# Where value buffers are cleared, the order of one DMA queue, and rows with a gap in a three-layer attention kernel

**Trace summary.** How to read it: one execution, slowest core, us unless ns; L and a number is a source line. 1 busy time by engine, 2 the same in 40 slices (tenths; PEclk the granted TensorE clock), 3 DMA queues, 4 the chain that set the end, 5 groups by cost and what they waited for, 6 DMA issues and landing times.

```text
span 142.4 us, 2956 instructions; the slowest of 8 cores (138.9 to 143.5 us)
## 1 busy us (share of the span) xinstructions
PE 122.0 (86%) x885; PEld 80.1 (56%) x895; DVE 109.2 (77%) x319; ACT 93.0 (65%) x192; POOL 83.8 (59%) x183
## 2 busy tenths in 40 slices
PE   3795499967968797799889999999998999899992
PEld 1253254534535565566557888547775566677771
DVE  1649978999999999999999974593896997850501
ACT  2233048667659696888879977379786877846160
POOL 2259105777768687879959863448155766940400
PEclk9999959999999999999999999999999999999999
DMA  3899200000000000000000000000000000000011
GB/s 75 212 142 303 72 0 0 2 0 5 0 0 5 0 5 0 0 2 5 0 0 0 5 0 2 0 2 7 0 0 0 5 0 0 0 5 0 0 37 37
DMA packets 3629, 3.30 MB, mean 23 GB/s; under 512 B 491, under 2 KB 2847, under 8 KB 3615
## 3 DMA queue, kind: packets, MB, share of 16 engines
q1 hardware_dynamic: 3039, 2.52, 6.1%
q10 hardware_dynamic: 576, 0.61, 3.0%
HBM read 2.86 MB, written 0.26 MB: 22 GB/s over the span
## 4 chain that ended last, share of the span: by engine, by line
PE 38%; DVE 35%; issue 12%; POOL 5%; ACT 3%; DVEq 0%; POOLq 0%
PE probsT L1453 7%; PE scores_or_hidden L1423 5%; DVE exp L1190 5%; DVE inv_sums_dw L1180 5%; DVE sums L1164 4%; PE prelude L1522 4%; DVE neg_max L1132 4%; PE probsT L1460 4%; PE out L1484 4%; DVE low_qk L1093 3%; PE scores_or_hidden L1501 3%; POOL exp L1011 3%; DVE normed L1084 2%; PE prelude L1388 2%; PE prelude L1377 2%
## 5 line engine op out<-in xcount | busy, mean ns | idle before, releaser
L1011 POOL TENSOR_SCALAR exp<-exp,inv_sums_dw 128x77 f32<-128x77 f32 (+1 forms) x96 | 32.9, 361 | 7.9 <-DVE inv_sums_dw L1180 3.6
L1003 POOL TENSOR_TENSOR half_sums<-exp 128x312 f32<-128x312 f32 (+1 forms) x24 | 23.6, 987 | 17.2 <-ACT exp L1305 11.8
L1453 PE MATMUL probsT<-ident,exp 128*77 128x128 f32 (+1 forms) x192 | 29.0, 279 | 2.7 <-issue 1.1
L1453 PEld LDWEIGHTS probsT<-ident,exp 128*77 128x77 f32 (+1 forms) x192 | 21.6, 145 | 9.7 <-issue 5.7
L1460 PE MATMUL probsT<-zeros,identb 128*128 128x512 bf16 x63 | 20.5, 431 | 3.3 <-DVE head_of_channel L1032 2.3
L1325 ACT ACTIVATE z_intT<-probsT,flip_c 128x512 bf16<-128x512 f32 (+1 forms) x32 | 21.5, 679 | 2.6 <-PE probsT L1453 2.5
L1132 DVE TENSOR_REDUCE neg_max<-scores_or_hidden 128x8 f32<-128x616 f32 (+1 forms) x24 | 22.2, 926 | 0.8 <-PE scores_or_hidden L1423 0.7
L1315 ACT ACTIVATE exp<-exp,inv_sums_dw 128x77 f32<-128x77 f32 (+1 forms) x56 | 17.1, 361 | 4.0 <-DVE inv_sums_dw L1180 2.3
L1423 PE MATMUL scores_or_hidden<-k_by_head,q 32*128 32x308 f32 (+2 forms) x64 | 12.1, 411 | 5.1 <-DVE k_by_head L1106 3.5
L1305 ACT ACTIVATE exp<-scores_or_hidden,c_scores 128x1024 f32<-128x1024 f32 (+1 forms) x16 | 15.1, 942 | 2.0 <-PE scores_or_hidden L1436 2.0
L1436 PE MATMUL scores_or_hidden<-neg_max_parts,identb 128*128 128x512 bf16 (+1 forms) x64 | 13.9, 339 | 1.8 <-DVE neg_max_parts L1146 1.7
(11 more groups left out here) (88 smaller groups left out, 223.2 us busy)
## 6 DMA issues: line engine op xcount, KB each, us to landing
w_att<-in_w_att SPq DMA_DIRECT2D x2, 256.0 KB, 9.9
ff_w<-in_ff_w SPq DMA_DIRECT2D x1, 512.0 KB, 9.9
mlp_w<-in_mlp_w SPq DMA_DIRECT2D x2, 256.0 KB, 9.3
rows<-in_rows ACTq DMA_DIRECT2D x1, 320.0 KB, 8.4
x<-in_x SPq DMA_DIRECT2D x2, 128.0 KB, 3.3
w_att<-in_w_att ACTq DMA_DIRECT2D x1, 256.0 KB, 5.3
ff_w<-in_ff_w SPq DMA_DIRECT2D x1, 256.0 KB, 11.7
out_x<-x SPq DMA_DIRECT2D x2, 128.0 KB, 1.8
```

The source lines that it names most:

```text
L1003: pool.tensor_tensor(halves[:, u.k % 2, :, 0:ne // 2], e[:, :, 0:ne // 2], e[:, :, ne // 2:ne], ALU.add).then_inc(s_half, 1)
L1011: last = pool.tensor_scalar(e, e, rr[:, u.k % 2, h:h + 1], rounding(u), ALU.mult, ALU.add)
L1453: last = pe.transpose(pT[0:u.keys, h * P:(h + 1) * P], E[u.layer > 0][:, u.k % RING, h, 0:u.keys], ident[:, :])
```

**Old kernel.**

| | us |
|---|---|
| time, median of 3 (lowest to highest) | 147.01 (145.46 to 147.60) |
| span of the slowest core in the profile (of all 8: 138.9 to 143.5) | 142.4 (page) |
| PE busy | 122.0 (86%) |
| DVE (VectorE) busy | 109.2 (77%) |
| ACT (ScalarE) busy | 93.0 (65%) |
| POOL (GpSimd) busy | 83.8 (59%) |
| chain that ended last, by engine | PE 38%, DVE 35%, issue 12%, POOL 5%, ACT 3% |

**Computes.**

```python
def _attn(x, ctx, wq, wk, wv, wo, bo, dq, dk, dv, dw):        # 16 heads of 8
    q, k, v = heads(x @ wq), heads(ctx @ wk), heads(ctx @ wv)
    sim = einsum('bhid,bhjd->bhij', _fq(q, dq, 128.0, 8), _fq(k, dk, 128.0, 8)) * SCALE
    attn = softmax(sim)
    out = einsum('bhij,bhjd->bhid', _fq(attn, dw, 0.0, 8), _fq(v, dv, 128.0, 8))
    return merge(out) @ wo + bo
h1 = _ln(x);  x = _attn(h1, h1, ...) + x
h2 = _ln(x);  x = _attn(h2, context, ...) + x
a, g = split(_ln(x) @ ff_w1 + ff_b1);  x = a * gelu(g) @ ff_w2 + ff_b2 + x
# second block: float attention of _ln(x) over _ln(context), then x + gelu(_ln(x) @ W1 + b1) @ W2 + b2
```

**Patch.** GpSimd's `zeros` step goes. The quantised value buffers 0 and 1 are cleared by VectorE ahead of its first statistics, value buffer 2 and a padding column by GpSimd behind its constants. The first attention weights are issued first on ScalarE's queue, and the semaphores of columns and deltas are parted. The negated maxima and inverse sums are stored as two rows of 4 with a gap, in a tile of three rows of 5; the operations on them take 3 x 4 elements in place of 8 (high part, scale) or 2 x 4 (low part).

```diff
 POOL_ORDER = """rstd a1.0 a1.2
-zeros 0
 bias a1.0
-zeros 1 2
 half 0 1
...
-        nm = sb("neg_max", [P, 2, HU])
-        mhl = sb("neg_max_parts", [P, 2, 2, HU], BF16)
+        nm = sb("neg_max", [P, 2, 3, 5])
+        mhl = sb("neg_max_parts", [P, 2, 2, 12], BF16)
...
-        ri = sb("inv_sums", [P, 2, HU])
-        rr = sb("inv_sums_dw", [P, 2, HU])
+        ri = sb("inv_sums", [P, 2, 3, 5])
+        rr = sb("inv_sums_dw", [P, 2, 12])
...
             pool.memset(full[:, :], PMAX).then_inc(s_zero, 1)
+            pool.memset(E[1][:, :, :, M:M + 1], 0.0).then_inc(s_zero, 1)
+            pool.memset(vbd[2][:, :, :].rearrange("j q e -> j (q e)"), 0.0).then_inc(s_zero, 1)
...
-            def zeros(n):
-                zeroed = vbd[n][:, :, :].rearrange("j q e -> j (q e)")
-                pool.memset(zeroed if n == 2 else zeroed.bitcast(F32), 0.0).then_inc(s_zero, 1)
-                if n == 1:
-                    pool.memset(E[1][:, :, :, M:M + 1], 0.0).then_inc(s_zero, 1)
...
                               AX.XY, ALU.add).then_inc(s_const, 1)
+            for n in range(2):
+                dve.memset(vbd[n][:, :, :].rearrange("j q e -> j (q e)").bitcast(F32), 0.0).then_inc(s_vzero, 1)
+            dve.memset(nm[:, :, :, :], 0.0)
+            dve.memset(ri[:, :, :, :], 0.0)
...
-                dve.tensor_reduce(nm[:, u.k % 2, :].rearrange("p (b h) -> p b h", b=2),
+                dve.tensor_reduce(nm[:, u.k % 2, 0:2, 0:QH],
...
-                dve.tensor_scalar(mhl[:, u.k % 2, 0, :], nm[:, u.k % 2, :], ROUND512, ROUND512, ALU.add,
-                                  ALU.subtract).then_inc(s_hi, 1)
+                dve.tensor_scalar(mhl[:, u.k % 2, 0, :].rearrange("p (b h) -> p b h", h=QH), nm[:, u.k % 2, :, 0:QH],
+                                  ROUND512, ROUND512, ALU.add, ALU.subtract).then_inc(s_hi, 1)
...
-                dve.tensor_tensor(mhl[:, u.k % 2, 1, :], nm[:, u.k % 2, :], mhl[:, u.k % 2, 0, :],
-                                  ALU.subtract).then_inc(s_lo, 1)
+                hi, lo = (mhl[:, u.k % 2, part, 0:HU].rearrange("p (b h) -> p b h", h=QH) for part in range(2))
+                dve.tensor_tensor(lo, nm[:, u.k % 2, 0:2, 0:QH], hi, ALU.subtract).then_inc(s_lo, 1)
...
-                dve.reciprocal(ri[:, u.k % 2, :], sm[:, u.k % 2, :]).then_inc(s_ri, 1)
+                dve.reciprocal(ri[:, u.k % 2, 0:2, 0:QH],
+                               sm[:, u.k % 2, :].rearrange("p (b h) -> p b h", h=QH)).then_inc(s_ri, 1)
...
-                    dve.tensor_scalar(rr[:, u.k % 2, :], ri[:, u.k % 2, :], inv[:, 4 * u.layer + 3:4 * u.layer + 4], None,
-                                      ALU.mult).then_inc(s_rr, 1)
+                    dve.tensor_scalar(rr[:, u.k % 2, :].rearrange("p (b h) -> p b h", h=QH), ri[:, u.k % 2, :, 0:QH],
+                                      inv[:, 4 * u.layer + 3:4 * u.layer + 4], None, ALU.mult).then_inc(s_rr, 1)
...
-            for dst, src in small:
-                act.dma_start(dst, src).then_inc(s_small, 16)
             act.dma_start(w_att[0][:, :], a["w_att0"]).then_inc(s_watt[0], 16)
+            act.dma_start(cols[:, :], a["columns"]).then_inc(s_cols, 16)
+            act.dma_start(deltas[:, :], a["deltas"].to_broadcast([P, 8])).then_inc(s_deltas, 16)
             act.dma_start(rows[:, :], a["rows"].to_broadcast([P, len(ROWS) * D])).then_inc(s_rows, 16)
```

More of the change, by code:

```diff
@@ L909, in build @@
         s_x = [sem("loaded_x%d" % p) for p in range(len(x_loads))]
-        s_small, s_rows, s_ctx = sem("loaded_small"), sem("loaded_rows"), sem("loaded_context")
+        s_cols, s_deltas, s_rows, s_ctx = map(sem, ("loaded_columns", "loaded_deltas", "loaded_rows", "loaded_context"))
         s_watt = [sem("loaded_w_att%d" % n) for n in range(LAYERS)]
@@ L913, in build @@
         s_set, s_built, s_const = sem("pool_set"), sem("pool_built"), sem("dve_constants")
-        s_zero = sem("zeroed")
+        s_zero, s_vzero = sem("zeroed"), sem("values_zeroed")
         s_st6, s_stats, s_ve, s_rstd, s_hn, s_bias = map(sem, ("stats6", "stats", "vareps", "rstd", "hn", "bias"))
@@ L928, in transposes_read @@
             return (s_zd, float_to(u.k)) if j else (s_z, 2 * quantised_to(u.k) + float_to(u.k))
-        small = [(cols[:, :], a["columns"]), (deltas[:, :], a["deltas"].to_broadcast([P, 8]))]
         block = ctx.enter_context(nc.Block())
@@ L997, in half_sum @@
                 if u.layer:
-                    pool.wait_ge(s_zero, 4)
+                    pool.wait_ge(s_zero, 2)
                 wait(pool, s_sum, u.k - 1)
@@ L1012, in normalise @@
                 last.then_inc(s_xp, 1)
-            def zeros(n):
-                zeroed = vbd[n][:, :, :].rearrange("j q e -> j (q e)")
-                pool.memset(zeroed if n == 2 else zeroed.bitcast(F32), 0.0).then_inc(s_zero, 1)
-                if n == 1:
-                    pool.memset(E[1][:, :, :, M:M + 1], 0.0).then_inc(s_zero, 1)
             stages = {"rstd": rstd_of, "half": unit(half_sum), "xp": unit(normalise), "fkeys": float_keys,
-                      "bias": add_bias, "zeros": zeros}
+                      "bias": add_bias}
             for stage, of in program(POOL_ORDER):
@@ L1033, in _ @@
                               AX.XY, ALU.add).then_inc(s_const, 1)
+            for n in range(2):
+                dve.memset(vbd[n][:, :, :].rearrange("j q e -> j (q e)").bitcast(F32), 0.0).then_inc(s_vzero, 1)
+            dve.memset(nm[:, :, :, :], 0.0)
+            dve.memset(ri[:, :, :, :], 0.0)
             def constants(_):
-                dve.wait_ge(s_small, 16 * len(small))
+                dve.wait_ge(s_deltas, 16)
                 dve.reciprocal(inv[:, :], deltas[:, :]).then_inc(s_const, 1)
@@ L1122, in quantise_values @@
                 dve.tensor_scalar(vint[L][:, job.of, :].rearrange("j b c -> j (b c)"), low, QMAX, None, ALU.min)
-                dve.wait_ge(s_zero, L + 2)
+                dve.wait_ge(s_vzero, L + 1)
                 dve.tensor_scalar(
@@ L1156, in shift @@
                                   S[:, bank:bank + 2, 0:QH * M].rearrange("p b (h j) -> p b h j", h=QH),
-                                  nm[:, u.k % 2, :].rearrange("p (b h) -> p b h", b=2).unsqueeze(3)
-                                  .to_broadcast([P, 2, QH, M]),
+                                  nm[:, u.k % 2, 0:2, 0:QH].unsqueeze(3).to_broadcast([P, 2, QH, M]),
                                   ALU.add).then_inc(s_shift, 1)
@@ L1179, in scales @@
                 if u.quantised:
-                    dve.tensor_scalar(rr[:, u.k % 2, :], ri[:, u.k % 2, :], inv[:, 4 * u.layer + 3:4 * u.layer + 4], None,
-                                      ALU.mult).then_inc(s_rr, 1)
+                    dve.tensor_scalar(rr[:, u.k % 2, :].rearrange("p (b h) -> p b h", h=QH), ri[:, u.k % 2, :, 0:QH],
+                                      inv[:, 4 * u.layer + 3:4 * u.layer + 4], None, ALU.mult).then_inc(s_rr, 1)
                 else:
-                    dve.reciprocal(rr[:, u.k % 2, :], sm[:, u.k % 2, :]).then_inc(s_rr, 1)
+                    dve.reciprocal(rr[:, u.k % 2, 0:HU], sm[:, u.k % 2, :]).then_inc(s_rr, 1)
             def normalise(u):
@@ L1258, in affine @@
                     g, b = gain[job.name]
-                    act.wait_ge(s_small, 16 * len(small))
+                    act.wait_ge(s_cols, 16)
                     act.activation(hT[:, 0:n], pre[:, 0:n], ACT.Identity, scale=g, bias=b).then_inc(s_hT, 1)
@@ L1291, in scaled_values @@
                 else:
-                    act.wait_ge(s_zero, 5)
+                    act.wait_ge(s_zero, 3)
                     act.activation(vbd[2][:, :, :].rearrange("j q (h e) -> j q h e", h=QH)[:, :, :, 0:DH],
```

**Outcome.** Run time went down by 4.4%.

The changed kernel takes 140.22 us (median of four runs, 139.89 to 140.65) against 146.84 us (145.46 to 147.60) for the kernel before in the same comparison: a ratio of 0.9562, with a 95% interval of 0.9499 to 0.9624, about 6.4 us less. The span of the slowest core falls from 143.5 to 137.7 us, and the cores lie closer together: 135.4 to 137.7 us, where they ran from 138.9 to 143.5 us.

A forecast was written before the change was run, and what follows sets the result against it. A serial chain, mostly VectorE's, to about 73 us was taken as the bound, with TensorE behind it. 3.2 + 0.3 + 2.3 = 5.8 us took 147.0 to 141.2 us, between 138.8 and 144.4 us.

The forecast's parts named there:

- nothing was lost behind it, as predicted: Behind about 73 us: TensorE takes over there, and what is won earlier shifts it to the left.
- The opening, predicted as 3.2 us from the keys: Opening's four key expansions, 4.47 us against 0.87 us later: moving GpSimd's clears away wins 3.2 of 3.6 us.
- The 0.4 us set aside for GpSimd's bias addition: Opening: GpSimd's bias addition still meets the keys, so only 3.2 of the 3.6 us were counted.
- The early weights and VectorE's own clears, predicted as 0.3 us: Opening: weights up to 1.0 us earlier, but VectorE clears two buffers before the input's statistics; 0.3 us counted.
- the way to miss that the prediction named: VectorE's clears delay statistics past the weights and waits only move on: about 2 us left, 145 us; within 2%: 0.16.
- The rows, predicted as 2.3 of 5.6 us: Middle: the inverse sums' scale, 543 against 196 ns, stops waiting for GpSimd; 2.3 of 16 x 0.35 = 5.6 us counted.
- The prediction's caution, that part of the wait only moves on: Middle: low parts and the normalisations behind the scale should still wait, so only 2.3 of 5.6 us were counted.

**Why the prediction was right.**

**The main cause.** VectorE no longer waits for GpSimd, in two places. In the opening, GpSimd's clears of the value buffers stood beside VectorE's first work on keys, values or maxima and held it for 2.5 to 3.8 us in each of the eight cores. With the clears moved, the first exponential starts at 19.32 us in the slowest core of the profile, against 22.40 us. In the sixteen quantised units, the scale of the inverse sums and the high part of the maxima no longer wait: no scale of any core ran over 0.23 us, where the longest had taken 1.34 us. With the rows flat again and all else as changed, the kernel took 142.43 us; with the rows alone, 143.88 us; with both, 140.22 us, against 146.84 us before. By these four medians the opening is worth 3.7 to 4.4 us and the rows 2.2 to 3.0 us, whichever is added first; by the ratios to the kernel before, each part alone gives 3.0 and 2.3 us, and both together 6.4 us. So each gain is shown, and its size is known to about 1 us. In the slowest cores the last scale of the quantised units starts at 77.2 us in place of 83.0 us, and the span is shorter by the same 5.8 us: all of it was won before that point, and nothing was lost behind it, as predicted.

**The opening, predicted as 3.2 us from the keys.** The mechanism was right and the size fair, but it was read from one core. Which operation was caught depended on when the bias rows landed, for GpSimd added them just ahead of its clears: the keys in the slowest core and one other (4.5 to 4.6 us for work of 0.87 us), the rounding of the values in three (3.1 to 3.6 us for 0.28 us), the rounding ahead of the keys in one (4.24 us for 0.43 us), the high part of the first maxima in two (2.65 and 3.13 us for 0.17 us). As the metric is the slowest core, what counts is that no core can be caught there now; the spread of the cores fell from 4.6 to 2.3 us. The 0.4 us set aside for GpSimd's bias addition, which stays, was about right: beside it one or two short VectorE operations took 0.5 us more in several cores.

**The early weights and VectorE's own clears, predicted as 0.3 us.** This term was wrong: the first projection starts later than before in seven of the eight cores, by 0.3 to 1.6 us, and not earlier. VectorE's two clears of 1.12 us hold the first statistics to 4.80 us, and in three cores the input lands later still (5.08 to 5.21 us); before, the statistics started at 3.25 to 3.85 us. With the weights first and the clears out of the way they waited for the input to 4.10 to 5.25 us. With the old order of the queue put back in the changed kernel the time was 140.58 us, no clear difference. The first half of the way to miss that the prediction named, clears that delay the statistics past the weights, did happen, and was too small to undo the rest. What it still costs is open: with the rows alone changed, two cores in which the clears held nothing ahead of the first exponential began it at 15.72 and 15.81 us, and no core of the changed kernel begins it before 17.14 us.

**The rows, predicted as 2.3 of 5.6 us.** The scale did fall, from a mean of 542 to 218 ns, which is 16 x 0.324 = 5.2 us. The high part, which the sum left out, gave 16 x 0.100 = 1.6 us. The low part took back 16 x 0.114 = 1.8 us and the normalisations 16 x 0.073 + 24 x 0.012 = 1.5 us, and two steps that round the context's values 0.6 us. What remains is 2.9 us, and the kernel with two rows in place of three, from which these means are taken, is 143.15 - 140.22 = 2.9 us slower. With flat rows the same sum gives 2.8 us and the kernel was 2.2 us slower, so that the first sum meets its time so closely is partly chance. The prediction's caution, that part of the wait only moves on, was right; that it came this near has some luck in it, for a gain that it left out (1.6 us) and a take-back larger than it allowed for (3.9 against 3.3 us) cancel in part.

**Why three rows.** With the same gap but two rows the scale was back at 542 ns. What changed is the count of the outermost dimension: 3 in the source against 12 flat elements in the target, in place of 2 against 8. The number of elements changed with it, 12 for 8, and was not varied by itself; but forms of 256 elements waited before as well. That the count decides agrees with the Trainium skill (VectorE: DVE Perf Modes, "Mode 2×_2P"), by which the use of both ports needs these counts both even, or odd and equal. Whether the gap is needed beside the third row was not tried. The low part has two inputs in SBUF and still waits, as in this unit of the changed kernel, where it ends with a half-sum:

```profile
58.15 0.85 POOL L1001 TENSOR_TENSOR half_sums<-exp 128x312 f32<-128x312 f32 x1 [0.54 <-ACT exp L1300]
58.47 0.54 DVE L1142 TENSOR_TENSOR neg_max_parts<-neg_max,neg_max_parts 128x8 bf16<-128x8 f32 x1
```

The Trainium skill (SBUF — State Buffer, "Who interferes with whom") says that such an operation contends with a GpSimd operation that reads SBUF, and the trace agrees.

**Why the two attempts to win the opening's loss back failed.** With GpSimd's clear put behind VectorE's constants, the cast of the identity took 0.16 us in place of 2.28 us and the kernel 141.00 us, 0.8 us more than the changed kernel; with VectorE's clears moved behind its first statistics as well, it took 140.53 us. Behind each wait stood another of nearly the same length: VectorE's clears behind the cast (statistics still at 4.80 us), the late input behind the clears (4.10 to 5.25 us). The 0.8 us is not settled; the last section has what was seen beside it.

**What to carry to other kernels.**

Look at short VectorE operations whose duration jumps: where the long ones end together with a GpSimd operation, they are waits and not work. Here three rows of 4 into twelve flat elements, an odd outermost count on one side only, removed them for the price of four extra elements. Count what comes back: 3.9 of 6.8 us went to the next operations, which wait for GpSimd too. Work that GpSimd does behind a DMA's landing floats in time and differs by core, so look at all cores before a price is read from the slowest.

**What the runs showed of the hardware.**

A clear on VectorE did not wait for a clear on GpSimd (1.12 us beside one of 2.23 us, and 1.12 us with GpSimd idle), while a cast of 128x128 elements beside the same clear took 2.28 us in place of 0.16 us. The Trainium skill (SBUF — State Buffer, "Who interferes with whom") says that only the port pair shared by the two engines causes contention, and names the cast among the operations that can take it; the traces agree.

TensorE's first two projection multiplications took 0.67 to 0.70 us in some cores and 1.0 to 1.22 us in others, and the first exponential of the changed kernel came at 17.1 to 17.6 us in the one kind and 19.2 to 19.3 us in the other. In the four kernels where the cast of the identity waits (the changed one, flat rows, two rows, the old order of the queue), TensorE's multiplications by zeros start near 4.2 us and end at most 0.54 us ahead of the first transpositions; 6 of 32 cores were of the slow kind. Where the cast is free (the kernel before, the rows alone, the two attempts above) they start near 2.3 us, the idle time ahead of the transpositions is 0.35 to 2.44 us, and 21 of 32 cores were slow. This is the changed kernel's core 1, a quick one; the zeros' lines, the transpositions and the projection in its timeline:

```profile
4.21 3.00 PE L1455 MATMUL probsT<-zeros,identb 128*128 128x512 bf16 x7 [4.21 <-DVE head_of_channel L1023]
7.37 0.44 PE L1372 MATMUL prelude<-ident,normed 128*128 128x128 f32 x2 [0.16 <-DVE normed L1079]
7.64 0.38 PE L1455 MATMUL probsT<-zeros,identb 128*128 128x512 bf16 x1
8.55 0.67 PE L1383 MATMUL prelude<-normedT,w_att 128*128 128x256 f32 x2 [0.53 <-ACT normedT L1255]
```

With GpSimd's clear behind VectorE's constants, which frees the cast, seven of eight cores were slow, so the stall may have helped by accident and its removal may have cost the 0.8 us. That is a correlation over the runs' cores and was not tried by itself.

The granted clock shows only a part of this. It was 1.00 (2.4 GHz) from 2 to 20 us in the changed kernel's core 1 and in its slow core 4 alike, and up to 14 us in 23 of the 27 slow cores; in the other four it was 0.50 (1.2 GHz) between 9 and 11 us. Between 7 and 14 us it fell in 8 of the 32 cores where the cast is free and in none of the 32 where it waits. In the slowest core of before, TensorE had idled for 1.21 us ahead of the first transpositions and 1.29 us ahead of the first projection; its granted clock then had a mean of 0.65 between 7.4 and 10.6 us, and of 0.80 to 0.86 in stretches of 5 us up to 25 us. Five cores of before show such a fall between 5 and 25 us, and none of the changed kernel does, so part of the opening's gain may be TensorE's clock; no run separates the two.
